# One PSUM bank instead of two for the per-tile fix products of a graph layer, with the fix tiles placed earlier

**Profile.** The page is one execution under the profiler, slowest core; times in us unless marked ns, Lnnn a source line. Parts: engine busy times, 40 slices in busy tenths (PEclk is TensorE's granted clock), DMA queues, the critical chain, the costliest instruction groups (busy, mean ns, idle before and its releaser), DMA issues. The chain is left out here.

```text
span 688.6 us, 15464 instructions
## 1 busy us (share of the span) xinstructions
PE 599.7 (87%) x4505; PEld 550.5 (80%) x4505; DVE 519.4 (75%) x1808; ACT 438.5 (64%) x1048; POOL 424.2 (62%) x426
## 2 busy tenths in 40 slices
PE   2998997989999999899999999999999999899440
PEld 1887997888999998899999888787888888787310
DVE  6897756667676666767568998998999989899650
ACT  2444434576777676576666777777777787787640
POOL 1007877777777777777470275666676766666573
PEclk9999998999999999999999999999999999999755
DMA  7447575898798987988678899999999999997621
GB/s 259 150 127 230 199 237 183 294 324 290 267 322 297 312 290 263 296 298 260 225 243 279 269 270 300 296 296 316 314 311 329 318 294 326 324 300 245 196 94 40
DMA packets 70368, 180.42 MB, mean 262 GB/s; under 512 B 12990, under 2 KB 28800, under 8 KB 70287
## 3 DMA queue, kind: packets, MB, share of 16 engines
q1 hardware_dynamic: 50159, 131.75, 58.6%
q0 software_dynamic: 19584, 47.23, 21.0%
q10 hardware_dynamic: 544, 0.44, 0.2%
HBM read 102.23 MB, written 83.47 MB: 270 GB/s over the span
## 5 line engine op out<-in xcount | busy, mean ns | idle before, releaser
L855 DVE TENSOR_TENSOR xt_low<-xt_ps,xt_high 128x512 fp32r<-128x512 f32 x229 | 157.2, 687 | 120.2 <-ACT xt_high L1082 115.8
L1265 PE MATMUL y_ps<-w_low,xt_high 128*128 128x256 f32 x704 | 229.4, 326 | 0.0
L1265 PE MATMUL y_ps<-w_high,xt_high 128*128 128x256 f32 x704 | 199.6, 283 | 0.0
L1265 PE MATMUL y_ps<-w_high,xt_low 128*128 128x256 f32 x704 | 199.1, 283 | 0.0
L1082 ACT ACTIVATE xt_high<-xt_ps 128x512 fp32r<-128x512 f32 x229 | 137.2, 600 | 76.9 <-PE xt_ps L1232 76.7
L1113 ACT ACTIVATE y_out<-y_ps,rstd 128x256 f32<-128x256 f32 x352 | 146.9, 471 | 56.5 <-DVE rstd L893 56.4
L604 POOL DMA_INDIRECT gathered<-in_x,src_at x105 | 114.0, 1086 | 81.1 <-issue 79.0
L633 POOL DMA_INDIRECT out_rows<-y_fix,fix_at x99 | 99.0, 1000 | 96.4 <-ACT y_fix L1147 76.2
L1265 PEld LDWEIGHTS y_ps<-w_low,xt_high 128*128 128x128 f32 x704 | 134.6, 191 | 5.4
L1232 PE MATMUL xt_ps<-ident,x_in 128*128 128x128 f32 (+1 forms) x784 | 119.9, 276 | 20.8 <-DMA x_in<-in_x 6.1
L1265 PEld LDWEIGHTS y_ps<-w_high,xt_low 128*128 128x128 f32 x704 | 134.6, 191 | 3.3
(11 more groups left out here) (171 smaller groups left out, 792.5 us busy)
## 6 DMA issues: line engine op xcount, KB each, us to landing
x_in<-in_x SPq DMA_DIRECT2D x97, 512.0 KB, 5.0
out_rows<-y_out SPq DMA_DIRECT2D x97, 512.0 KB, 5.6
message_in<-message_rows SPq DMA_DIRECT2D x99, 128.0 KB, 5.4
block_space<-out_rows SPq DMA_DIRECT2D x10, 512.0 KB, 6.6
out_rows<-block_space SPq DMA_DIRECT2D x10, 512.0 KB, 4.3
ranks<-rank_table SPq DMA_DIRECT2D x12, 256.0 KB
w_rel<-in_L_gnn_weight SPq DMA_DIRECT2D x1, 2048.0 KB, 13.3
gathered<-in_x,src_at POOLq DMA_INDIRECT x105, 4.4
```

What stands on the lines that cost most here:

```text
L855: nc.vector.tensor_tensor(xt_low[:, q % XT_RING, :], xt_ps[q % 2][:, :], xt_high[:, q % XT_RING, :].bitcast(F32), ALU.subtract).then_inc(l ...
L1265: return nc.tensor.matmul(to, xt[:, at_row:at_row + P], w, start=start, stop=stop)
```

**Timings so far.**

| | us |
|---|---|
| median of 3 runs | 691.85 |
| lowest to highest | 690.63 to 693.29 |
| time of the profiled execution | 690.3 |
| its span | 688.6 |
| PE busy (whole span) | 599.7 |
| DVE busy | 519.4 |
| ACT busy | 438.5 |
| POOL busy | 424.2 |

**Task.**

```python
hx = einsum('ni,rio->rno', x, weight)
msg = hx[edge_type, src]
agg = segment_sum(msg, dst, num_segments=50000)
y = agg * 0.5 ** 0.5 + h_bias + (x @ loop_weight) * 0.5 ** 0.5
out = layernorm(x + y, axis=-1)          # eps 1e-5, no gain, no shift
```

**Patch.** Five things are altered together. The fix products use one PSUM bank (5) in place of two, and the main products get five in place of four; so a fix product now waits until its direct predecessor has been added. On TensorE a slot's fix product stands behind the slot's main products instead of ahead of them, and its addition (VectorE) and carry (ScalarE) move to the next slot, the addition right behind `low` and the reciprocals. The fix tiles are spread over the main slots up to six before the last (92 in 92 slots, then 6 plain ones, then 7 tiles behind; those 7 use several banks). The masks of the first 32 fix tiles are built during the message slots, into the space of the relation weights. GpSimd gathers the last groups with later bounds (only the last 3 tiles wait for the last store), orders the last two gathers behind a group of scatters, and drains before its last waits.

```diff
--- before.py
+++ after.py
@@ -37,9 +37,13 @@
 BEFORE_SORT = 4
 MIXED = 72
 PAUSE = 6
-TAIL = 11
-LAST = 7
+TAIL = 7
+LAST = 3
+PLAIN_END = 6
+LACKS_BEFORE = 10
+LACKS_LAST = 3
 STORE_LATE = 6
+MADE_EARLY = 32
 CODE_LOW = 1 << 10
 CODE_SPAN = 25 << 10
 CODE_JUMP = (1 << 15) - CODE_SPAN
@@ -63,7 +67,7 @@
         m += 1
     f, rest, first = 0, mains - m, m
     while m < mains:
-        until = (m + 1 - first) * (fixes - TAIL) // rest
+        until = min(fixes - TAIL, (m + 1 - first) * (fixes - TAIL) // (rest - PLAIN_END))
         slots.append(("m", m, tuple(range(f, until))))
         f = until
         m += 1
@@ -131,12 +135,12 @@
         elif q < LISTS_DONE:
             usable = range(5)
         else:
-            usable = range(6) if q < f_at[0] - 6 else range(4)
+            usable = range(6) if q < f_at[0] - 6 else range(5)
         b = min(usable, key=lambda k: last_use[k])
         bank.append(b)
         freed_by.append(last_use[b])
         last_use[b] = q
-    f_freed_by = [last_use[4], last_use[5]]
+    f_freed_by = last_use[5]
 
     WINDOWS = 10
     CHUNKS = FTP // WINDOWS
@@ -156,8 +160,9 @@
         return max(b + 1 for e, b in block_end.items() if e <= s)
 
     EARLY = (FT - LAST) // 4 * 4
-    EARLY_STEP = BROWS * (blocks_for(EARLY - 1) - blocks_for(AHEAD - 1)) // (EARLY - AHEAD)
-    EARLY_ROW = min(BROWS * blocks_for(i) - EARLY_STEP * i for i in range(EARLY))
+    STEPPED = EARLY - 8
+    EARLY_STEP = BROWS * (blocks_for(STEPPED - 1) - blocks_for(AHEAD - 1)) // (STEPPED - AHEAD)
+    EARLY_ROW = min(BROWS * blocks_for(i) - EARLY_STEP * i for i in range(STEPPED))
 
     message_rows = nc.dram_tensor("message_rows", (MROWS, D), F32).ap()
     rank_table = nc.dram_tensor("rank_table", (FTP, P), F16).ap()
@@ -440,13 +445,17 @@
             return y_ps[bank[q]][:, t * D:(t + 1) * D]
 
         def f_tile(i):
-            return y_ps[4 + i % 2][:, 0:D]
+            return y_ps[(5, 0, 1, 2, 3, 4, 5)[max(0, i - (FT - TAIL))]][:, 0:D]
+
+        def same_tile(i):
+            return w_rel[:, i * P:(i + 1) * P] if i < MADE_EARLY else same[:, i % WINDOW_RING, :]
 
         def at_slot(s):
             return slots[s] if 0 <= s < len(slots) else ("-", None, ())
 
         PART = R * KT * D // 8
         WINDOWS_AT = g_at[MPAIRS - 1] + 6
+        MASKS_AT = LISTS_AT + 16
 
         message_chunk = [buffer[:, :, :, :].rearrange("p b t d -> p (b t) d") for buffer in (x_in, y_out)]
         masks = [w_rel[:, b * WINDOWS * P:(b + 1) * WINDOWS * P].rearrange("p (j m) -> p j m", m=P) for b in range(2)]
@@ -541,6 +550,10 @@
                     sp.wait_ge(rank_table_out, 16)
                     for u in range(2):
                         load_ranks(u)
+                for u in range(MADE_EARLY // UNIT):
+                    if s == MASKS_AT + (u + 1) * UNIT:
+                        sp.wait_ge(same_built, (u + 1) * UNIT)
+                        load_ranks(u + 2)
                 if s - 7 in late_at:
                     store_late(late_at[s - 7])
                 if s + 4 in late_at:
@@ -554,7 +567,7 @@
                     if f + 6 < FT:
                         wait(sp, f_product, f - 1)
                         load_window(f + 6)
-                    if f % UNIT == UNIT - 1 and f // UNIT + 2 < UNITS:
+                    if f >= MADE_EARLY and f % UNIT == UNIT - 1 and f // UNIT + 2 < UNITS:
                         sp.wait_ge(same_built, f + 1)
                         load_ranks(f // UNIT + 2)
             for i in range(2):
@@ -595,6 +608,12 @@
             pool.wait_ge(bound_made, 1)
             nc.gpsimd.tensor_copy(early_bound[:, :], early_bound_i[:, :]).then_inc(bound_made, 1)
             pool.wait_ge(bound_made, 2)
+            nc.gpsimd.affine_select(out=early_bound[:, :], in_=early_bound[:, :], compare_op=ALU.is_gt, fill=float(BROWS * (BLOCKS - LACKS_BEFORE)), base=STEPPED,
+                                    pattern=[[0, 1]], channel_multiplier=-1).then_inc(bound_made, 1)
+            pool.wait_ge(bound_made, 3)
+            nc.gpsimd.affine_select(out=early_bound[:, :], in_=early_bound[:, :], compare_op=ALU.is_gt, fill=float(BROWS * (BLOCKS - LACKS_LAST)), base=STEPPED + 4,
+                                    pattern=[[0, 1]], channel_multiplier=-1).then_inc(bound_made, 1)
+            pool.wait_ge(bound_made, 4)
             nc.gpsimd.affine_select(out=early_bound[:, :], in_=early_bound[:, :], compare_op=ALU.is_gt, fill=float(SKIP), base=EARLY,
                                     pattern=[[0, 1]], channel_multiplier=-1).then_inc(bound_made, 1)
 
@@ -622,7 +641,7 @@
                         held[i] = n
 
             def gather_fix(i):
-                blocks = blocks_for(i) if i < EARLY else BLOCKS
+                blocks = blocks_for(i) if i < STEPPED else BLOCKS - LACKS_BEFORE if i < STEPPED + 4 else BLOCKS - LACKS_LAST if i < EARLY else BLOCKS
                 rows = min(N, blocks * BROWS)
                 wait_stored(blocks)
                 nc.gpsimd.indirect_dma_start(y_fix[:, i % FIX_RING, :], None, out[0:rows, :],
@@ -656,16 +675,23 @@
                 pool.wait_ge(message_moved, j + 1)
                 scatter(j)
             assert early_fix == AHEAD
+            def gather_group(n):
+                for i in group_tiles(n):
+                    if i == 4 * n and n >= 4:
+                        pool.wait_ge(fix_scattered[(n - 4) % 4], fix_gathers(n - 4))
+                    gather_fix(i)
+
             for n in range(FGROUPS):
-                for i in group_tiles(n + 2):
-                    if i == 4 * (n + 2) and n >= 2:
-                        pool.wait_ge(fix_scattered[(n - 2) % 4], fix_gathers(n - 2))
-                    gather_fix(i)
+                if n < FGROUPS - 4:
+                    gather_group(n + 2)
                 for i in group_tiles(n):
                     pool.wait_ge(f_normed, i + 1)
                     scatter_fix(i)
+                if FGROUPS - 4 <= n < FGROUPS - 2:
+                    gather_group(n + 2)
             pool.wait_ge(flag_ready, 1)
             flag = pool.value_load(repair_flag[0:1, 0:1], min_val=0, max_val=1 << 20)
+            nc.gpsimd.drain()
             for n in range(FGROUPS - 4, FGROUPS):
                 pool.wait_ge(fix_scattered[n % 4], fix_gathers(n))
             for j in range(MPAIRS - OUT_RING, MPAIRS):
@@ -900,8 +926,9 @@
             def same_ranks(i):
                 if i % UNIT == 0:
                     dve.wait_ge(ranks_loaded[(i // UNIT) % 2], 16 * (i // UNIT // 2 + 1))
-                wait(dve, f_product, i - WINDOW_RING + 1)
-                nc.vector.tensor_scalar(same[:, i % WINDOW_RING, :], ranks[:, (i // UNIT) % 2, i % UNIT, :], row_rank[:, i:i + 1], None, ALU.is_equal).then_inc(same_built, 1)
+                if i >= MADE_EARLY:
+                    wait(dve, f_product, i - WINDOW_RING + 1)
+                nc.vector.tensor_scalar(same_tile(i), ranks[:, (i // UNIT) % 2, i % UNIT, :], row_rank[:, i:i + 1], None, ALU.is_equal).then_inc(same_built, 1)
 
             def add_rows(i):
                 dve.wait_ge(fix_gathered[(i // 4) % 4], fix_gathers(i // 4))
@@ -948,7 +975,7 @@
                     nc.vector.tensor_copy(rank_row[0:FTP, 0:1], key_rank[0:FTP, RUN:P]).then_inc(rank_rows_ready, 1)
                 if k == 1:
                     dve.wait_ge(keys_ready, 1)
-                    dve.wait_ge(bound_made, 3)
+                    dve.wait_ge(bound_made, 5)
                     link(nc.vector.tensor_tensor(key_eq[0:FTP, :], key_f[0:FTP, :], next_f[0:FTP, :], ALU.is_gt))
                     link(nc.vector.scalar_tensor_tensor(out=key_eq[0:FTP, :], in0=next_f[0:FTP, :], scalar=0.0, in1=key_eq[0:FTP, :],
                                                         op0=ALU.is_ge, op1=ALU.mult))
@@ -990,6 +1017,8 @@
                     reciprocals_held(late_at[s - 2])
                 if s - 3 in group_end:
                     fix_reciprocals(group_end[s - 3])
+                for f in fs_before:
+                    add_rows(f)
                 if kind_before == "m" and before >= HOLD:
                     take_stats(before)
                 if s - 3 in group_end:
@@ -1000,14 +1029,16 @@
                     fix_take_stats(f)
                 if s - 1 in group_end:
                     fix_aggregate(group_end[s - 1])
+                if s == MASKS_AT:
+                    dve.wait_ge(rel_split, 8)
+                if 0 <= s - MASKS_AT < MADE_EARLY:
+                    same_ranks(s - MASKS_AT)
                 for f in fs:
-                    add_rows(f)
-                if s == f_at[0] - 3:
-                    for i in range(3):
+                    if MADE_EARLY <= f + 3 < FT - TAIL + 3:
+                        same_ranks(f + 3)
+                if s == f_at[FT - TAIL]:
+                    for i in range(FT - TAIL + 3, FT):
                         same_ranks(i)
-                for f in fs:
-                    if f + 3 < FT:
-                        same_ranks(f + 3)
                 if s in late_at:
```

(18 more changed lines are left out.)

**Estimate beforehand.** The prediction took a loop through TensorE, ScalarE and VectorE, closed once a slot by the single fix bank, to bound the fix stage at 3.05 us a slot. Sum: 691.85 + 20 (stage) - 15.5 (tail), about 696 us, range 679 to 707.

**After the run.** Slower: a run takes 3.5% more time than it did.

The changed kernel takes 716.2 us (median of 4 runs, 714.21 to 717.71) against 691.28 us for the kernel before beside it: a ratio of 1.035, 95% interval 1.0325 to 1.0383. It is 25 us slower. The profiled executions have spans of 688.6 us and 715.9 us, 27.3 us apart; that of the changed kernel is its longest of the four (717.71 us), so the spans lie a little further apart than the medians.

The account below looks back on a forecast made before the run.

Parts of the forecast that it names:

- a ring of transposes, copy, low part, addition and fix product: Fix stage, single fix bank: fix product waits for its predecessor's addition behind the same slot's low part; near 3.03 us a slot.
- ScalarE's scalings delay a copy now and then: Fix stage: ScalarE's norms should now and then delay a copy, taking the slot from near 3.03 to 3.05 us.
- the fifth main bank is worth up to 22 us: Fix stage: removes TensorE's main-bank wait, 0.23 us a slot over 98 slots; the single fix bank takes this back.
- 295 us for the stage against 274, +20 us: Fix stage: 92 slots at 3.05 us plus 6 plain at 2.4, against 98 at 2.80; about 20 us more.
- the tail 15.5 us shorter: Behind the main slots: GpSimd has 10 issues behind the last store instead of 22, 14 us counted; the drain comes on top.
- the drain: End of the tail: priced at a gain of 1 to 2 us.
- the masks made earlier lie off the path: Masks made earlier: claimed to lie off the loop of the fix stage; no cost was counted.
- The strongest way to the other side: Fix stage: hand-overs overlap, loop 2.85 us or less, tail's gain whole, about 679 us; faster by over 0.5% given 0.32.
- a balance of 4.5 us: Whole kernel: 20 us more in the fix stage against 15.5 us less in the tail.

**Why the prediction was right in its direction and wrong in its size.**

**The main cause.** A slot is the step, two row tiles, that every engine works through in one fixed order; the fix stage is the 98 last main slots, from the bias product of main pair 98 to the last main product. The fix product was put at the end of a slot and made to wait for work that stands on VectorE (the addition of the product before) and on ScalarE (the carry of its first row) behind the transposes of that same slot. So TensorE, ScalarE and VectorE pass one slot round a ring, and no engine can run ahead. The fix products waited 34.6 us of 230 us for the addition, where they had waited 0.5 us for anything; a slot of the fix stage went from 2.78 to 3.23 us, and the stage from 271.6 to 308.8 us. With the second fix bank and the old order both put back, and all else left as changed, the fix products waited 4.5 us, the stage was 279.3 us and the kernel took 688.14 us, level with the kernel before. Either half costs by itself: the single fix bank alone (the other given to the main products), in the old kernel, 718.89 us; the new order with two banks 704.69 us against 688.14 us with the old order. The two costs do not add up (with both the kernel took 716.2 us); that only the slower of two rings is felt would explain it, but this is argued and not measured.

**Forecast: a ring of transposes, copy, low part, addition and fix product closes once a slot, about 3.03 us.** Right. Two slots in four take 3.06 and 3.08 us, and the first two, before any fix group was scaled, 2.99 and 3.00 us. With one fix bank kept, and the addition and the carry moved to the front of their queues, the same early slots took 2.52 us: that is what the ring alone costs, about 0.5 us a slot. The Trainium skill, "PSUM — Partial Sum Buffer", section "Engine vs sequencer instructions", says that VectorE's queue is strict first in, first out; by that rule, the trace agrees: the addition started at 640.24 us, 0.69 us after the low part ahead of it, though its product was made from 637.32 us on.

**Forecast: ScalarE's scalings delay a copy now and then, 0.02 us a slot, so 3.05 us; VectorE's group work is not in the sum.** This is the step that failed. The mean is 3.23 us, and 92 x 0.18 is 16.6 us, most of the 20 us by which 716.2 lies above the forecast of 696. The excess sits in two slots of four. One takes 3.52 us, 0.45 above the bare ring, because two scalings (1.09 us together) stand ahead of the copy: 10 us over 92 slots. One takes 3.26 us, 0.19 above it, where VectorE's work on the group (the four fix tiles that are normalised together) stands ahead of the low part: 4 us. The rest is the bare ring itself, 3.07 instead of 3.03 us. In the ring no station has time in hand: what is still running at a station when the slot's work arrives goes into the slot, and what is over by then does not. The group's other two scalings took as long (1.08 us) and cost 0.02 us. With the scalings spread over four slots the slot of 3.52 us came down to 3.07, but waits for gathered rows of up to 1.1 us took its place in about every second group of four slots, and the kernel stayed at 714.45 us.

**Forecast: the fifth main bank is worth up to 22 us, and the single fix bank takes it back.** Right in kind: the main products' wait for a bank, in the 230 us from 400 us on, fell from 18.5 us to 0.0. But the forecast named the bank alone. The carry, moved behind the copy, closes a second ring: with two fix banks in the new order the fix products still waited 28.1 us in that stretch, 26.6 of them for the carry, at 3.10 us a slot. With one bank and both addition and carry moved to the front of their queues the slot was 3.10 us too, the wait now running through the scalings and the carry. So whether a fifth bank can pay in this kernel stays open; no run had it without a ring. The forecast's 22 us look too much in any case, by an estimate from the traces: from 400 to 630 us the DMA engines were busy for 0.95 of the time before the change, so with the same transfers at most 0.05 x 230, about 11 us, of the 18.5 us of waits could have come back there. With a tile in every slot their busy time was about 2.8 us a slot (0.87 of 230 us for 71 slots, and 0.95 for 79 with the old order), which leaves little below the 2.88 us that a slot took with the old order and two fix banks. No run tests this bound.

**Forecast: 295 us for the stage against 274, +20 us.** The stage took 308.8 us against 271.6, +37.2 us. It is 13.8 us above the 295: the 16.6 us above, less 1.7 us because the six slots without a tile took 12.7 us instead of 14.4, and less about 1 us because the slot of the first tile waits for nothing. Another 2.4 us came from taking every slot of before at 2.80 us where the mean over the stage was 2.77.

**Forecast: the tail 15.5 us shorter, 1 to 2 us of it by the drain.** It is 11.9 us shorter. (The tail is what comes behind the last main product.) GpSimd's last issues of the changed kernel, from its timeline (the last issue of the kernel before started at 677.27 us):

```profile
692.42 1.00 POOL L647 DMA_INDIRECT y_fix<-out_rows,fix_at  x1 [0.30 <-issue]
697.94 1.03 POOL L652 DMA_INDIRECT out_rows<-y_fix,fix_at  x1 [4.51 <-ACT y_fix L1178]
...
705.74 0.98 POOL L652 DMA_INDIRECT out_rows<-y_fix,fix_at  x1 [0.30 <-issue]
```

and VectorE's timeline just ahead:

```profile
691.61 0.38 DVE L948 BATCH_NORM_AGGREGATE fix_mean_var<-fix_stats 128x2 f32<-128x6 f32 x4
695.01 0.48 DVE L938 SCALAR_TENSOR_TENSOR y_fix<-y_fix,raw_scale,y_ps 128x256 f32<-128x256 f32 x1 [3.03 <-DMA y_fix<-out_rows,fix_at]
...
695.87 0.16 DVE L955 RECIPROCAL fix_rstd<-fix_std 128x4 f32<-128x4 f32 x1
```

The count of issues behind the last store was right, 10 (from 689.76 us) instead of 22 (from 649.88 us before), but they were taken to run one behind another, with 1 us allowed for what ends the tail. The 22 took 28.4 us and the 10 took 17.0 us, 11.4 us less where 14 had been counted, because GpSimd stood still for 4.51 us behind the three gathers: the last but one group was not yet scaled. Its moments were there at 692.0 us, but its reciprocals stand on VectorE behind the addition of the last group's first tile, which waited 3.03 us for a gather. So all seven scatters came in a row from 697.94 us, and the last issue ended 26.3 us after the last main product, where the forecast leaves about 22.7. The drain did as priced: from the end of the last issue to the end of the span it was 9.2 us with it (706.7 to 715.9) and 10.4 us without (678.2 to 688.6), 1.2 us; the other profiles split the same way, 9.1 to 9.2 us in the four with it, 10.4 us in the one without, and in GpSimd's code the drain is all that was changed behind the last issue.

**Forecast: the masks made earlier lie off the path.** Nearly: the fix stage starts 1.9 us later after the change, and 3.3 us later in the kernel with the old order. The last slots ahead of the stage already have the fifth main bank, so like is compared with like by the banks: in the kernel before with one fix bank the stage started at 368.2 us, and in the three kernels with the changed head and one fix bank at 370.7 to 371.5; with two fix banks it was 369.7 us, and 370.8 and 373.0. So the changed head costs 1.1 to 3.3 us. How much of that is the masks, no run separates.

**The strongest way to the other side** was a ring of 2.85 us or less, and 679 us. The hand-overs did not overlap: no slot of the repeating four was under 3.06 us. That the kernel would be slower was forecast at a chance of only 0.51, on a balance of 4.5 us. In the profiled executions that balance became 27.3 us: 17.2 us more than forecast in the stage, 3.6 us less gained in the tail, and 1.9 us ahead of the stage, all to the slower side.

**What to carry to other kernels.**

Before an operation is moved to the end of a step, or a buffer taken from a ring of two, write down for each of its waits which step's work it waits for; a wait on the same step's copy or subtraction on another engine closes a ring, and the step is then as long as the ring, even though no engine is full. Ask this of every input of the moved operation: here the addition and the carry each closed one, and undoing one left the other. Once a ring is closed, go through it slot by slot, not on average, and add what each engine is still doing when the ring's work reaches it: here 0.45 us of 1.09 us of scalings in one slot, and 0.02 us of 1.08 us in the next.

A wait that a change removes says what it may give at most; here 18.5 us of bank wait were taken away and 34.6 us of another wait came for it in the same 230 us. How busy the DMA engines are (0.95 there) bounds it further. The Trainium skill, "PSUM — Partial Sum Buffer", section "PSUM bank collisions raise a hardware error", tells to guard PSUM by bank and not by address, so the unused half of the fix bank is no second buffer by its rule; no run here tried it.

**What the runs showed that was not expected.**

Moving the addition and the carry to the front of their queues, which takes no work away and looks free, left the slot at 3.10 us, and the kernel at 702.46 us: from 400 to 630 us VectorE waited 31.8 us for the carry and ScalarE 28.8 us for the reciprocals. And in the kernel before, with nothing changed but one fix bank for two (the other given to the main products), the tail's chain of carries went from 1.91 us to 2.42 us a tile; TensorE there waited 1.23 us for the addition at each tile, where it had waited 0.72 us for the carry.
